# Four blocks with layer norms between them: roots on GpSimd, norms in groups of tiles, setup transposes among the last attention scores

## The edit

A root is now GpSimd's: VectorE writes the variance, drains and signals s_va; GpSimd raises it to the power -0.5 and signals s_rt; ROOTS gives the order of the 20 roots of a batch. The norms between blocks go in groups: tiles 0 to 5 and 6 to 7 behind attention, four and four elsewhere, and their order on each engine puts the first group beside work of the stage before or behind. The next block begins once its own tiles are transposed. The transposes and copies of the ternary weights stand among the scores of the last query tile of batch 0. X of batch 1 is loaded again by a DMA in place of GpSimd's copy from XF; the result is stored in two halves; the negated FZ is made once; V's and K's constants for batch 1 are set at the end of batch 0; the loads of the transposed weights in batch 1 are issued earlier, and the sum of the factors moves to the middle of the feed-forward.

```diff
@@ -99,6 +101,15 @@
     return plan
+def late_slot(step):
+    _, _, j, g = step
+    q = j * G0 + g
+    if q == 31:
+        return 8
+    return q // 3 if q % 3 == 2 and q < 24 else None
 class Arena:
...
@@ -524,18 +539,25 @@
                     for j in range(3):
                         sp.dma_start(QT[SPLIT + j:SPLIT + j + 1, :, i * P:(i + 1) * P],
                                      MS[j * H0:(j + 1) * H0, :]).then_inc(s_mr, 16)
+                    if b > 0 and i == 1:
+                        sp.wait_ge(s_qxt, (b + 1) * NT)
+                        sp.wait_ge(s_wts, 32)
+                        sp.dma_start(w1T.rearrange("p k h -> p (k h)"), w1T_d).then_inc(s_w1, 16)
+                if b > 0:
+                    sp.wait_ge(s_mr, (b + 1) * NT * 48)
+                    sp.wait_ge(s_ol, (b + 1) * NT)
+                    sp.wait_ge(s_pv, (b + 1) * nunits)
+                    sp.dma_start(w2T.rearrange("p k c -> p (k c)"), w2T_d).then_inc(s_w2, 16)
                 if b == 0:
                     loop_constants()
-                sp.wait_ge(s_s, b * BLOCKS * NT + NT)
                 if b == 0:
+                    sp.wait_ge(s_s, NT)
                     sp.dma_start(fac[:, 0], factors[:, 0:P, :].rearrange("r p e -> p r e")).then_inc(s_fac, 16)
                     sp.dma_start(fac[:, 1], factors[:, P:, :].rearrange("r p e -> p r e")).then_inc(s_fac, 16)
-                else:
-                    sp.wait_ge(s_wts, 32)
-                    sp.dma_start(w1T.rearrange("p k h -> p (k h)"), w1T_d).then_inc(s_w1, 16)
-                    sp.dma_start(w2T.rearrange("p k c -> p (k c)"), w2T_d).then_inc(s_w1, 16)
                 sp.wait_ge(s_s, b * BLOCKS * NT + 2 * NT)
...
@@ -584,15 +606,21 @@
                 if b + 1 < NB:
                     sp.wait_ge(s_gg, b * NT + 1)
                     sp.dma_start(XF, xv(b + 1)).then_inc(s_x, 16)
-                sp.wait_ge(s_res, b + 1)
-                sp.dma_start(out[b:b + 1].rearrange("o (t p) c -> p (o t) c", p=P), X[:]).then_inc(s_out, 16)
-            sp.wait_ge(s_out, 16 * NB)
+                result = out[b:b + 1].rearrange("o (t p) c -> p (o t) c", p=P)
+                for g in range(2):
+                    sp.wait_ge(s_res, 2 * b + g + 1)
+                    sp.dma_start(result[:, 4 * g:4 * g + 4], X[:, 4 * g:4 * g + 4]).then_inc(s_out, 16)
+                if b + 1 < NB:
+                    sp.wait_ge(s_out, 32 * (b + 1))
+                    sp.dma_start(X[:], xv(b + 1)).then_inc(s_xr, 16)
+            sp.wait_ge(s_out, 32 * NB)
         @block.gpsimd
         def _(pool):
             nc.gpsimd.memset(rate[0:64], 1.0)
             nc.gpsimd.memset(onesc[:], 1.0)
+            nc.gpsimd.memset(power[:], -0.5)
             pool.drain().then_inc(s_zero, 1)
...
-            for b in range(NB):
-                pool.wait_ge(s_out, b * 16)
-                nc.gpsimd.tensor_tensor(touch[:], onesc[:], onesc[:], ALU.mult)
-                pool.drain()
+            def root(b, name, dst, lo=0, hi=NT):
+                pool.wait_ge(s_va, rooted(b, name))
+                nc.gpsimd.tensor_tensor(dst[:, lo:hi], var[:, lo:hi], power[:, lo:hi], ALU.pow).then_inc(s_rt, 1)
+            def attention_constants():
                 nc.gpsimd.memset(KT[SPLIT:SPLIT + 3, :, :], 1.0)
                 pool.drain()
...
-                    pool.wait_ge(s_x, (b + 1) * 16)
-                    nc.gpsimd.tensor_tensor(X[:], XF, onesc[:].unsqueeze(2).to_broadcast([P, NT, C]), ALU.mult)
-                    pool.drain().then_inc(s_xf, 1)
+            attention_constants()
+            for b in range(NB):
+                root(b, "att", rstd)
                 for i in range(NT):
                     r = i % 2
                     pool.wait_ge(s_spl, b * NT + i + 1)
@@ -729,12 +759,23 @@
                     loop_constants()
                     ternary_weights()
+                root(b, "att_a", coef, 0, NT - 2)
+                root(b, "ff_a", rstd, 0, NT - 2)
+                root(b, "att_b", coef, NT - 2, NT)
+                root(b, "ff_b", rstd, NT - 2, NT)
...
                         nc.gpsimd.tensor_tensor(HQ[:, 0], HQ[:, 0], HQ[:, k], ALU.add)
                         pool.drain()
                     pool.drain().then_inc(s_hs, 1)
+                for half in range(2):
+                    g = slice(4 * half, 4 * half + 4)
+                    root(b, f"ffq_{half}", rstd, g.start, g.stop)
+                    root(b, f"ffo_{half}", coef, g.start, g.stop)
+                    root(b, f"ss_{half}", rstd, g.start, g.stop)
+                root(b, "bc", rstd, 0, 2 * NT)
...
         def _(act):
-            def transposed_input(b, block):
-                for i in range(NT):
+            def transposed_input(b, block, lo=0, hi=NT):
+                for i in range(lo, hi):
                     act.wait_ge(s_xtp, b * BLOCKS * NT + block * NT + i + 1)
                     nc.scalar.copy(XT[:, :, i * P:(i + 1) * P],
...
-                act.drain()
-                act.wait_ge(s_fz, 13 * 16)
-                dst = [w1T.rearrange("p k h -> p (k h)"), w2T.rearrange("p k c -> p (k c)")]
-                for u in range(8):
-                    act.wait_ge(s_wtp, u + 1)
-                    nc.scalar.copy(dst[u // 4][:, (u % 4) * 512:(u % 4 + 1) * 512], PS[:, u % 4, :]).then_inc(s_wtc, 1)
-                act.wait_ge(s_wtc, 8)
-                act.dma_start(w1T_d, dst[0]).then_inc(s_wts, 16)
-                act.dma_start(w2T_d, dst[1]).then_inc(s_wts, 16)
-                nc.scalar.activation(rate[64:128], alog[64:128], ACT.Exp)
-                act.drain()
-                nc.scalar.mul(rate[64:128], rate[64:128], -1.0).then_inc(s_na, 1)
+            weights = [w1T.rearrange("p k h -> p (k h)"), w2T.rearrange("p k c -> p (k c)")]
+            def late_constants(n):
+                act.wait_ge(s_wtp, n + 1)
+                src = PS[:, MAX_BANKS[n % 3], :]
+                if n == 0:
+                    nc.scalar.copy(rows[:], src[:, 0:4 * PAIRS].rearrange("p (k r) -> p k r", k=4)).then_inc(s_wtc, 1)
+                    act.wait_ge(s_kw, 16 * NCONST)
+                    act.wait_ge(s_zero, 2)
+                    nc.scalar.copy(steps[0:112], steps_f)
+                    nc.scalar.copy(heads, heads_f.rearrange("p (k c) -> p k c", k=4)).then_inc(s_kc, 1)
+                    act.drain()
+                    act.wait_ge(s_fz, 13 * 16)
+                else:
+                    u = n - 1
+                    if n == 8:
+                        act.wait_ge(s_pv, nunits - 2 * G0 + 1)
+                    nc.scalar.copy(weights[u // 4][:, (u % 4) * 512:(u % 4 + 1) * 512], src).then_inc(s_wtc, 1)
+                if n == 8:
+                    act.wait_ge(s_wtc, 9)
+                    act.dma_start(w1T_d, weights[0]).then_inc(s_wts, 16)
+                    act.dma_start(w2T_d, weights[1]).then_inc(s_wts, 16)
...
@@ -836,6 +888,8 @@
                         act.wait_ge(s_pv, b * nunits + max(u - 2 * G0 + 1, 0))
                         nc.scalar.activation(PB[:, u % (2 * G0), :], PS[:, 2 + u % 2, :], ACT.Exp).then_inc(s_p, 1)
+                        if b == 0 and i == NT - 1 and late_slot(step) is not None:
+                            late_constants(late_slot(step))
                         u += 1
                     elif kind == "local2":
                         act.wait_ge(s_slu, b * NT + i + 1)
...
+                            transposed_input(b, 1, k - 1, k + 1)
+                    if b == 0 and half == 1:
+                        act.wait_ge(s_fz, 13 * 16)
+                        nc.scalar.mul(NFZ[0:96], FZ[0:96], -1.0).then_inc(s_nz, 1)
                     for c in range(KC):
                         act.wait_ge(s_yf, b * 4 + half * 2 + c + 1)
@@ -891,12 +952,11 @@
                         act.wait_ge(s_y, b * 4 + half * 2 + j + 1)
                         i = half * 4 + 2 * j
                         nc.scalar.copy(S[:, i:i + 2, :].rearrange("p t c -> p (t c)"), PS[:, (7, 5)[j], :]).then_inc(s_s, 2)
-                transposed_input(b, 2)
-                act.wait_ge(s_fz, 13 * 16)
-                nc.scalar.mul(NFZ[0:96], FZ[0:96], -1.0).then_inc(s_nz, 1)
-                for i in range(NT):
-                    act.wait_ge(s_in, b * NT + i + 1)
-                    nc.scalar.copy(BCD[:, i, :], PS[:, 2 + i % 2, 0:3 * NS]).then_inc(s_inc, 1)
+                for g in range(2):
+                    transposed_input(b, 2, 4 * g, 4 * g + 4)
+                    for i in range(4 * g, 4 * g + 4):
+                        act.wait_ge(s_in, b * NT + i + 1)
+                        nc.scalar.copy(BCD[:, i, :], PS[:, 2 + i % 2, 0:3 * NS]).then_inc(s_inc, 1)
                 def copy_x(i):
...
@@ -1027,71 +1087,70 @@
         @block.vector
         def _(dve):
-            def moments(src, arrived=None):
-                for i in range(NT):
+            def moments(src, lo=0, hi=NT, arrived=None):
+                for i in range(lo, hi):
                     if arrived is not None:
```

(260 more changed lines are left out.)

43 lines of the change are left out of this document (25 added, 18 removed).

## The program it belongs to

```python
def _layernorm(x, axis=-1, eps=1e-05):
    return (x - mean(x)) / sqrt(var(x) + eps)
x = x + _layernorm(_L0_attn_ref(_layernorm(x), wq, wk, wv, wo))   # 16 heads, 4 kv heads; causal + local window
x = x + _layernorm(_L0_ffn_ref(_layernorm(x), W_fc, W_proj))      # ternary weights, relu^2, rms_norm over 1024
x = x + _layernorm(_L1_attn_ref(_layernorm(x), W_in, W_out, ...)) # state-space block: rms of B and C, rotation,
                                                                  # scan, silu gate, rms_norm over 512, W_out
x = x + _layernorm(_L1_ffn_ref(_layernorm(x), factors, bias))     # sum over 8 ranks of x @ factors[r]
```

## The kernel as it stood

| what | value |
|---|---|
| profiled execution | 1687.4 us (span 1685.6 us) |
| PE busy | 1338.0 us, 79% |
| VectorE (DVE) busy | 1161.7 us, 69% |
| ScalarE (ACT) busy | 911.3 us, 54% |
| GpSimd (POOL) busy | 407.8 us, 24% |
| attention, last tile's scores, batch 0 (254 to 286 us) | PE 26.63 and ACT 21.47 of 32 us busy |
| around attention's end, batch 1 (1117 to 1145 us) | PE 8.82 and DVE 18.47 of 28 us busy |
| around the feed-forward's end, batch 1 (1204 to 1234 us) | PE 9.20 and DVE 19.51 of 30 us busy |
| from the end of batch 0's rank products (829 to 865 us) | PE 11.81 and DVE 28.15 of 36 us busy |
| normalisation of batch 1's input, 8 instructions | 7.98 us; of other inputs 2.67 us |
| GpSimd's copy of X, beside it | 3.72 us |
| GpSimd's touch, 128x1 | 0.19 us |
| product for NFZ on ScalarE (L896), twice | 3.6 us each |

### One profiled run, no edit

The page is one execution under the profiler, slowest core; times in us unless marked ns, Lnnn a source line. Parts: engine busy times, 40 slices in busy tenths (PEclk is TensorE's granted clock), DMA queues, the critical chain, the costliest instruction groups (busy, mean ns, idle before and its releaser), DMA issues. The chain is left out here.

```text
span 1685.6 us, 39873 instructions
## 1 busy us (share of the span) xinstructions
PE 1338.0 (79%) x15736; PEld 801.3 (48%) x15816; DVE 1161.7 (69%) x2021; ACT 911.3 (54%) x1524; POOL 407.8 (24%) x383
## 2 busy tenths in 40 slices
PE   4688887785689999999346889859667999999882
PEld 3433322343367666666235333214234676666651
DVE  5679852526489999992676678332463999999836
ACT  4523465333478788864125345633244788877640
POOL 4899900220132222220043000002202222222200
PEclk9679999897699999999766899988876999999996
DMA  4000010200422222210000000010004222222100
GB/s 155 1 2 2 1 35 13 87 13 1 113 52 64 50 62 50 59 43 26 1 26 1 2 2 2 1 51 0 13 19 107 53 63 50 62 50 62 28 1 25
DMA packets 36545, 61.02 MB, mean 36 GB/s; under 512 B 15040, under 2 KB 24000, under 8 KB 35920
## 3 DMA queue, kind: packets, MB, share of 16 engines
q1 hardware_dynamic: 36144, 57.39, 13.7%
q10 hardware_dynamic: 288, 2.10, 0.3%
HBM read 18.70 MB, written 7.01 MB: 15 GB/s over the span
## 5 line engine op out<-in xcount | busy, mean ns | idle before, releaser
L754 POOL TENSOR_TENSOR region<-region 128x1024 f32<-128x1024 f32 x64 | 153.2, 2394 | 491.9 <-DVE region L1264 491.9
L838 ACT ACTIVATE region<-PS 128x512 f32<-128x512 f32 x288 | 164.2, 597 | 129.2 <-PE PS L1489 87.5
L1127 DVE TENSOR_REDUCE region<-PS 128x1 f32<-128x512 f32 (+3 forms) x304 | 180.8, 653 | 69.5 <-PE PS L1442 44.2
L1662 PEld LDWEIGHTS PS<-region 64*64 64x64 f32 x4096 | 136.9, 135 | 39.6 <-issue 39.6
L1662 PE MATMUL PS<-region 64*64 64x64 f32 x4096 | 154.4, 224 | 0.0
L1380 PE MATMUL PS<-ident,S 128*128 128x128 f32 x128 | 34.9, 421 | 140.3 <-DVE S L1065 137.6
L1439 PE MATMUL PS<-region 96*128 96x512 bf16 (+3 forms) x384 | 117.7, 358 | 25.3 <-DVE region L1127 17.6
L735 POOL TENSOR_TENSOR region<-region 128x512 f32<-128x512 f32 x28 | 35.4, 1265 | 407.0 <-ACT region L882 406.4
L1489 PE MATMUL PS<-region 99*128 99x512 bf16 x288 | 111.2, 408 | 19.8 <-ACT region L838 18.6
L1269 DVE TENSOR_TENSOR region<-region 128x1024 f32<-128x1024 f32 x64 | 117.0, 1828 | 0.1
L950 ACT COPY region<-PS 128x512 f32<-128x512 f32 x128 | 74.6, 583 | 60.5 <-PE PS L1647 60.2
(11 more groups left out here) (267 smaller groups left out, 3052.2 us busy)
## 6 DMA issues: line engine op xcount, KB each, us to landing
region<-region SPq DMA_DIRECT2D x256, 128.0 KB, 2.3
region<-parts_scratch SPq DMA_DIRECT2D x8, 448.0 KB, 7.6
region<-in_L_ffn_factors_dram SPq DMA_DIRECT2D x2, 1024.0 KB, 7.7
out_dram<-X SPq DMA_DIRECT2D x2, 1024.0 KB, 4.4
parts_scratch<-region SPq DMA_DIRECT2D x2, 768.0 KB, 3.2
w_in_s<-in_L_attn_W_in_dram SPq DMA_DIRECT2D x1, 1216.0 KB, 7.7
X<-in_L_attn_x_dram SPq DMA_DIRECT2D x1, 1024.0 KB, 5.7
region<-in_L_ffn_W_fc_dram SPq DMA_DIRECT2D x1, 1024.0 KB, 6.0
```

The costliest lines, as they stand in the source:

```text
L754: nc.gpsimd.tensor_tensor(PB1[:, r], PB1[:, r], PB2, ALU.add).then_inc(s_bb, 1)
L838: nc.scalar.activation(PB[:, u % (2 * G0), :], PS[:, 2 + u % 2, :], ACT.Exp).then_inc(s_p, 1)
L1127: nc.vector.reduce_max(MB[:, h:h + nh, k0 // 4], src, AX).then_inc(s_smu, 1)
L1662: last = mm(PS[q, 2 + half, (i % 4) * P + 64 * c:(i % 4) * P + 64 * c + 64], PB1[q, r, t], PC1[q, r, t], start=True, stop=True, tile_posit ...
```

## Expected

Between blocks the kernel was taken to be bound by a chain through VectorE while TensorE waits. Savings of 27 + 36 + 3 + 32 + 7 + 3 = 108 us gave a forecast of 1583 us, range 1562 to 1610.

## Measured

The edit saved 6.2% of the run time.

The kernel after takes 1585.27 us in the median (1582.44 to 1590.03, four runs), the kernel before 1691.14 us (1689.44 to 1692.31); the ratio is 0.9378, with a 95% interval of 0.9354 to 0.9402. On another chip five runs gave 1578.43 us (1575.85 to 1586.56) and a ratio of 0.9351 (0.9329 to 0.9373). The predicted 1583 us lies 2 us from the first and 5 us from the second.

What follows compares the result with a forecast made beforehand.

Steps and rivals of the forecast that it cites:

- Attention to feed-forward: Wait after attention: 16 us saved in each batch, less 5 us given back by batch 0's setup transposes; 27 us.
- Feed-forward to step projections: Chain after the feed-forward to the last copy of the step projections: 18 us saved a batch, 36 us.
- B and C's root: The root of B and C, handed to GpSimd: 1.5 us saved twice, 3 us.
- The ending: End of each batch, with groups of four beside the gate and rank products: 16 us saved a batch, 32 us.
- The batch boundary: Between batches: loses GpSimd's copy of X, beside which normalisation took 7.98 us instead of 2.67, and a root; 7 us.
- First root and last store: Start and end of the kernel: first root and shorter last store save 3 us.
- The price of a root: A root on GpSimd estimated at 0.7 us with both semaphore hops, against 2.76 us on VectorE.
- The way to the other side: Slow power: about 20 roots on the path at 8 us each would cost 146 us, making 1729 us; slower: chance 0.02.
- The low clock: Shorter waits leave TensorE less time at its low clock: a few us, not counted in the sum.

## Looking back

### Why the prediction was right

The forecast was 1583 us, the sum of six terms (108 us less), and 1585.27 us was measured. **The cause of the gain is that most of VectorE's chain between two blocks no longer stands bare:** its first group of tiles runs beside the stage before, and its roots run on GpSimd, some of them beside VectorE's other work. By the trace the three places where groups were made gave 103 us in two batches (35 in the gaps behind attention, 35 behind the feed-forward, 33 in the endings); the smaller gains and losses elsewhere nearly cancel. The mechanism was the one forecast. The span fell by 102 us, the medians by 106. That the sum came within 2 us is in part luck: two terms were 5 us too high together, and a price that was too low was made up inside two others, as the list shows.

- **Attention to feed-forward, predicted 27 us.** The gap fell from 20.0 to 2.6 and from 19.8 to 2.4 us: 17.4 each where 16 was said, with six tiles done under the last scores and not four. The setup transposes among the last scores were to give back 5; with them alone moved back behind attention, attention of batch 0 was 6.0 us shorter, a figure good to a few us only, since that stretch wanders. The feed-forward became 2.1 and 2.0 us longer, which the sum left out: TensorE spends 1.3 us in it on the transposes of tiles 4 to 7, and its first 3.8 and 3.4 us ran at the lower clock, where before it was 2.5 and 2.3. Net: 34.8 - 6.0 - 4.1, or about 25 us.
- **Feed-forward to step projections, predicted 36 us.** 17.1 and 18.2 measured, 35.3 together. Not all of it comes of groups and roots: before, ScalarE's pass for the negated FZ (1232.94 to 1236.56 us) held up the first copy of the step projections, which after follows 1.0 us behind the first product, by some 2 us a batch, an estimate from these rows. No run takes that pass away alone.
- **B and C's root, predicted 3 us: nothing.** The stretch is 8.5 us where it was 8.4. The term was mis-sized because the power was priced at 0.7 us whatever its width; over 16 columns it takes 2.90 us. With its wait moved behind the scan the stretch fell to 7.5 us.
- **The ending, predicted 32 us.** 17.3 and 15.9 measured, 33.1 together.
- **The batch boundary, predicted 7 us: 4.7.** With GpSimd's copy of X put back the boundary took 14.4 us in place of 11.2, so the copy had cost 3.2 and not 5.3. The sum took VectorE's whole delay, and overlooked that TensorE and ScalarE transpose and copy tiles for some microseconds behind the normalisation in any case.
- **First root and last store, predicted 3 us.** 0.9 at the start and 1.5 at the end.
- **The price of a root, 0.7 us, was too low,** and this cost little. Four columns take 1.01 us and 1.15 us from variance to use. With the roots alone moved to GpSimd, in the old order, the kernel took 1679.86 us against 1694.56: 15 us, or some 0.8 us for each of the 18 roots between blocks, not two. In groups, 0.45 us too few on the 18 bare roots behind the feed-forward and in the endings is 8 us by the count, and yet those two terms came out as forecast; so other durations in them were put as much too long, and which they were is not traced.
- **The way to the other side, a power of 8 us, did not come.** With every root computed twice the span was 1611.5 us against 1584.8, and 11 roots of 20 in a batch proved bare, 22 in all where about 20 were said. At that number a power would have to cost about 5 us more to undo the 102 us, an estimate that counts no further root as bare.
- **The low clock,** a few us not counted. The mean granted clock rose from 0.893 to 0.914 of 2.4 GHz, but TensorE's busy time did not fall (1338.0 to 1345.4 us), so no gain of it is seen. Behind the gap of 2.4 us the first matmuls still take up to 1.22 us each, as those behind the gap of 20 us did before (1.219), against 0.59 later. So the first products of that stage run at the lower level, 1.2 GHz, in both kernels, and the shorter wait won nothing there. What the level costs shows in batch 0 of the kernel with GpSimd's copy of X, whose code is the same there: the clock was back at full 1.3 us before the feed-forward began, and that took 62.6 us in place of 64.5.

One thing the prediction didn't say, though its numbers rest on it, is that in two of the three places the two halves of the change need each other. The roots alone gave 16 us of span, everything but the roots 51, all together 102. By place, in both batches:

| saved, us | gaps behind attention | behind the feed-forward | endings |
|---|---|---|---|
| roots alone on GpSimd | 4.1 | 6.4 | 5.3 |
| everything but the roots | 34.8 | 13.0 | 7.1 |
| both | 34.8 | 35.3 | 33.1 |

Behind attention all of it comes without the roots: the groups, and in batch 0 the moved setup transposes, whose 6.5 us were paid again in attention, as far as one pair of traces can tell. In the other two places the old roots, of 2.84 us on VectorE, took most of it back: the first group behind the feed-forward was ready at 1170.8 us, 4 us after TensorE's last sum ended, and the steps took 28.6 us in place of 17.1, the endings 40.4 in place of 27.3.

### What to carry to other kernels

Cut a chain between two stages into groups of tiles and let the first run under the stage before; but each group pays the fixed steps of the chain again. Where the first group doesn't finish well under the stage before, first move those steps to an engine that is idle: here the groups gave 20 us of 68 without that. Before you credit an offloaded step, ask for its width (here 0.70 us for two columns, 2.90 for 16) and put the wait at the first use and not at the place where the step was. Don't count on a gain from work moved out of a bare gap into a stage that two engines already pace: nine small steps cost 6.5 us in the gap and, by one pair of traces, 6.0 us among the scores.

### What the runs showed of the hardware

- GpSimd's power costs by columns: 0.70, 1.01, 1.32, 1.64 and 2.90 us for 2, 4, 6, 8 and 16 columns of 128 partitions, about 0.38 us and 0.157 us a column (2.20 us for 14 more). Perfetto Trace Analysis of the Trainium skill (section GPSIMD Engine Instruction) says to treat a GpSimd instruction's span in a profile as unreliable. Here the spans hold: VectorE goes on 0.03 us after such a span ends (1568.51 and 1568.54), and doubled powers lengthened the steps by 3.0 and 3.7 us and the ending by 6.5, where three and six more powers of about 1.1 us are 3.3 and 6.6.
- A hand-over from VectorE to GpSimd and back is cheap: 0.11 us from the variance's end to the power's start, 0.03 us back.
- A GpSimd copy of 128x2048 in float32 (3.68 us) held VectorE's 128x256 instructions almost wholly: eight of them took 5.96 us beside it and 2.68 without.
- In some kernels the time of an execution goes with TensorE's mean granted clock. The kernel after took 1575.85 us at 0.921, 1577.98 at 0.919, 1578.43 at 0.917, and 1583.72 and 1586.56 at 0.913 on one chip; with the later wait for B and C's root the six executions went from 1575.96 us at 0.924 to 1588.67 at 0.910 in the same order. With the doubled roots or GpSimd's copy of X, whose times lay within 7 us, no such order shows. What makes the clock differ is not shown.
